# Attention over heads of 8 columns: operands of 24 rows in three row groups of the array

### What is the reference?

```python
def _L3_attn_ref(x, qkv_w, proj_w, proj_b):
    B, N, C = x.shape
    H = NUM_HEADS
    D = C // H
    scale = D ** (-0.5)
    qkv = (x @ qkv_w.T).reshape(B, N, 3, H, D).transpose(2, 0, 3, 1, 4)
    q, k, v = (qkv[0], qkv[1], qkv[2])
    attn = jnp.einsum('bhnd,bhmd->bhnm', q, k) * scale
    attn = jax.nn.softmax(attn, axis=-1)
    out = jnp.einsum('bhnm,bhmd->bhnd', attn, v)
    out = out.transpose(0, 2, 1, 3).reshape(B, N, C)
    return out @ proj_w.T + proj_b
```

### Which lines change?

For heads of 8 columns the three parts of a product stand one behind the other, so an operand has 24 rows. It is held three times: at rows 0 to 23 with the shift in row 24, for the scores; at rows 32 to 55 and at rows 64 to 87 for the maxima, which the two matmuls of a pair use in turn. A head is laid out by 18 transfers in place of 6. The clears before the attention are fewer. For heads of 32 columns all stays as it was.

```diff
--- before.py
+++ after.py
@@ -1001,7 +1001,14 @@
     return hd if hd == COL else hd + 1
 
 
-SPLIT_ROWS, MAX_ROW = slice(0, 96), 96
+class Operand:
+
+
+    def __init__(self, first, between, parts, hd):
+        self.first, self.between, self.parts = first, between, parts
+        self.products = slice(first, first + between * (parts - 1) + hd)
+        self.shifted = slice(first, first + between * parts + 1)
+        self.shift = first + between * parts
 
 
 class Projected:
@@ -1019,8 +1026,13 @@
         self.QC, self.QW = QC, -(-NQ // QC) * QC
 
         self.bufs = 2 if hd == COL else 3
-        self.QS = [sb(f"QS{i}", [MAX_ROW + 1, self.QW], F32R) for i in range(self.bufs)]
-        self.KS = [sb(f"KS{i}", [MAX_ROW + 1, NPAD], F32R) for i in range(self.bufs)]
+        self.for_scores = Operand(0, hd, 3, hd)
+        self.for_maxima = [self.for_scores] if hd == COL else [Operand(first, hd, 3, hd) for first in (32, 64)]
+        self.held = [self.for_scores] if hd == COL else [self.for_scores, *self.for_maxima]
+        top = self.held[-1].shift + (1 if hd == COL else 0)
+        self.QS = [sb(f"QS{i}", [top, self.QW], F32R) for i in range(self.bufs)]
+        self.KS = [sb(f"KS{i}", [top, NPAD], F32R) for i in range(self.bufs)]
+        self.layout_count = 6 * len(self.held)
         self.of = (queries, keys)
 
         self.blocks = [(x, j, h) for x in (1, 0) for j in range(self.of[x][0].blocks) for h in range(HALVES)]
@@ -1048,11 +1060,10 @@
 
         at = slice(self.hd * (u % self.per), self.hd * (u % self.per + 1))
         dst, n = (self.KS if x else self.QS)[u % self.bufs], self.N if x else self.NQ
-        for r, part in zip((0, 32, 64), (self.hi, self.lo, self.hi) if x else (self.hi, self.hi, self.lo)):
-            yield dst[r:r + self.hd, 0:n].bitcast(F32), part[x][at, :].bitcast(F32)
-
-
-LAYOUTS = 6
+        for operand in self.held:
+            for k, part in enumerate((self.hi, self.lo, self.hi) if x else (self.hi, self.hi, self.lo)):
+                r = operand.first + operand.between * k
+                yield dst[r:r + self.hd, 0:n].bitcast(F32), part[x][at, :].bitcast(F32)
 
 
 def prepare_attention(nc, core, name, hd, wq, wk, wv, taug, V, qk):
@@ -1075,13 +1086,10 @@
         block = ctx.enter_context(nc.Block())
         chunks = V[:, 0:HEADS * NCH * VN].rearrange("p (h n d) -> p h n d", h=HEADS, n=NCH)
         NJ = len(qk.blocks)
-        if hd == 32:
-            clears = [(x[0:MAX_ROW, qk.NQ:qk.QW].bitcast(F32), 0.0) for x in qk.QS]
-            clears += [(x[0:MAX_ROW + 1, N:NPAD].bitcast(F32), 0.0) for x in qk.KS]
-        else:
-            clears = [(x[0:MAX_ROW, :].bitcast(F32), 0.0) for x in qk.QS]
-            clears += [(x[0:MAX_ROW + 1, :].bitcast(F32), 0.0) for x in qk.KS]
-        clears += [(x[MAX_ROW:MAX_ROW + 1, 0:N].bitcast(F32), 1.0) for x in qk.KS]
+        clears = [(x[0:qk.for_maxima[-1].products.stop, qk.NQ:qk.QW].bitcast(F32), 0.0) for x in qk.QS if qk.QW > qk.NQ]
+        clears += [(x[qk.for_scores.shifted, N:NPAD].bitcast(F32), 0.0) for x in qk.KS]
+        shift = qk.for_scores.shift
+        clears += [(x[shift - shift % COL:shift + 1, 0:N].bitcast(F32), 1.0) for x in qk.KS]
 
         @block.sync
         def _(sp):
@@ -1095,7 +1103,7 @@
                 sp.wait_ge(lo_done, through)
                 for dst, part in qk.layouts(0, x):
                     sp.dma_start(dst, part).then_inc(laid_out, 16)
-            sp.wait_ge(laid_out, 16 * LAYOUTS)
+            sp.wait_ge(laid_out, 16 * qk.layout_count)
 
         @block.gpsimd
         def _(pool):
@@ -1320,7 +1329,7 @@
         def wait_layout(eng, u):
 
             if u >= 1:
-                eng.wait_ge(laid_out[u % qk.bufs], 16 * LAYOUTS * len(range(u % qk.bufs or qk.bufs, u + 1, qk.bufs)))
+                eng.wait_ge(laid_out[u % qk.bufs], 16 * qk.layout_count * len(range(u % qk.bufs or qk.bufs, u + 1, qk.bufs)))
 
         @block.gpsimd
         def _(pool):
@@ -1353,7 +1362,7 @@
                 u, (first, end) = k // steps, segments[k % steps]
                 sp.wait_ge(neg_done, k + 1)
                 for c in range(first, end):
-                    sp.dma_start(QS[u % qk.bufs][MAX_ROW:MAX_ROW + 1, QC * c:QC * (c + 1)].bitcast(F32),
+                    sp.dma_start(QS[u % qk.bufs][shift:shift + 1, QC * c:QC * (c + 1)].bitcast(F32),
                                  neg[0:QC, k % 2, c - first:c - first + 1].bitcast(F32)).then_inc(row_loaded[k % 2], 16)
 
             def lay_out(u, k):
@@ -1361,7 +1370,8 @@
                     sp.wait_ge(exp_done, NCH * steps * (u - qk.bufs + 1))
                 if u // qk.per >= 1:
                     sp.wait_ge(item_done, projects_of[u // qk.per][-1] + 1)
-                for dst, part_of in [*qk.layouts(u, 1), *qk.layouts(u, 0)][2 * k:2 * k + 2]:
+                per = qk.layout_count // 3
+                for dst, part_of in [*qk.layouts(u, 1), *qk.layouts(u, 0)][per * k:per * (k + 1)]:
                     sp.dma_start(dst, part_of).then_inc(laid_out[u % qk.bufs], 16)
 
             def store(g):
@@ -1436,8 +1446,8 @@
                     wait_layout(pe, u)
                 first, end = segments[what[0]]
                 for i, (c, kb) in enumerate(what[1]):
-
-                    mm = pe.matmul(psM[0:QC, bank + i, 0:KB], QS[u % qk.bufs][SPLIT_ROWS, QC * c:QC * (c + 1)], KS[u % qk.bufs][SPLIT_ROWS, KB * kb:KB * (kb + 1)],
+                    r = qk.for_maxima[i % len(qk.for_maxima)].products
+                    mm = pe.matmul(psM[0:QC, bank + i, 0:KB], QS[u % qk.bufs][r, QC * c:QC * (c + 1)], KS[u % qk.bufs][r, KB * kb:KB * (kb + 1)],
                                    start=True, stop=True)
                 mm.then_inc(max_ready, 1)
 
@@ -1450,7 +1460,7 @@
                     row_wait(pe, g)
                 if n >= RING:
                     pe.wait_ge(exp_done, n - RING + 1)
-                r = slice(0, MAX_ROW + 1)
+                r = qk.for_scores.shifted
                 pe.matmul(psS[:, n % RING, 0:TB], KS[u % qk.bufs][r, P * c:P * (c + 1)], QS[u % qk.bufs][r, TB * s:TB * (s + 1)],
                           start=True, stop=True).then_inc(s_ready, 1)
```

### What did one profiled run look like?

How to read it: one execution, slowest core, us unless ns; L and a number is a source line. 1 busy time by engine, 2 the same in 40 slices (tenths; PEclk the granted TensorE clock), 3 DMA queues, 4 the chain that set the end, 5 groups by cost and what they waited for, 6 DMA issues and landing times. The chain is left out here.

```text
span 2413.7 us, 46061 instructions; the slowest of 8 cores (2390.6 to 2413.7 us)
## 1 busy us (share of the span) xinstructions
PE 2113.2 (88%) x15663; PEld 1311.1 (54%) x15663; DVE 1612.8 (67%) x3990; ACT 1358.7 (56%) x3013; POOL 1149.1 (48%) x1039
## 2 busy tenths in 40 slices
PE   7799999358999999999999999999386996899984
PEld 3677777155555555555555555554145554455542
DVE  4688887446778777787877777785234662677842
ACT  2688888113665666666666666666122552366661
POOL 3112120001999999889999999999102003000000
PEclk9899999556999999999999999999675996699995
DMA  5222221202112122021212112010303000122101
GB/s 173 40 49 52 45 50 24 40 21 53 40 27 67 40 54 53 28 65 27 77 30 61 46 41 70 13 54 13 100 6 69 1 1 16 23 28 32 27 20 25
DMA packets 101009, 102.61 MB, mean 43 GB/s; under 512 B 71287, under 2 KB 89496, under 8 KB 97768
## 3 DMA queue, kind: packets, MB, share of 16 engines
q1 hardware_dynamic: 100776, 99.67, 18.3%
HBM read 44.37 MB, written 26.63 MB: 29 GB/s over the span
## 5 line engine op out<-in xcount | busy, mean ns | idle before, releaser
L1574 DVE TENSOR_REDUCE a_part_max<-a_psM 128x1 f32<-128x448 f32 (+1 forms) x1600 | 983.9, 673 | 302.9 <-PE a_psM L1440 302.0
L1547 ACT ACTIVATE a_prob<-a_psS 128x448 f32<-128x448 f32 (+1 forms) x1800 | 821.7, 540 | 363.9 <-PE a_psS L1454 358.8
L1440 PE MATMUL a_psM<-a_KS,a_QS 96*128 96x448 f32 (+1 forms) x1792 | 660.4, 390 | 26.5 <-DVE a_part_max L1574 14.0
L1454 PE MATMUL a_psS<-a_QS,a_KS 97*128 97x448 f32 (+1 forms) x1800 | 674.3, 391 | 9.9 <-DMA a_QS<-a_neg 4.0
L1348 POOL TENSOR_TENSOR a_sums<-a_sums,a_prob 128x448 f32<-128x448 f32 x448 | 522.2, 1166 | 64.2
L1348 POOL TENSOR_TENSOR a_sums<-a_prob 128x448 f32<-128x448 f32 x448 | 511.4, 1161 | 34.8 <-ACT a_prob L1547 34.8
L1454 PEld LDWEIGHTS a_psS<-a_QS,a_KS 97*128 97x128 f32 x1800 | 338.5, 190 | 267.7 <-ACT a_prob L1547 142.8
L1440 PEld LDWEIGHTS a_psM<-a_KS,a_QS 96*128 96x128 f32 (+1 forms) x1792 | 335.4, 191 | 118.4 <-DVE a_part_max L1574 75.8
L1469 PE MATMUL a_psO<-a_prob,a_V 128*32 128x448 f32 (+1 forms) x3456 | 398.7, 543 | 0.0
L525 ACT ACTIVATE na_S<-na_S,na_low 112x280 f32<-112x280 f32 x448 | 223.2, 524 | 39.1 <-DVE na_low L557 36.9
L459 PE MATMUL na_psT<-ident,na_S 112*100 112x112 f32 (+1 forms) x1344 | 201.8, 262 | 15.0 <-ACT na_probT L513 12.3
(11 more groups left out here) (290 smaller groups left out, 1930.0 us busy)
## 6 DMA issues: line engine op xcount, KB each, us to landing
scratch_a_part<-a_O SPq DMA_DIRECT2D x56, 224.0 KB
a_sides<-scratch_a_part SPq DMA_DIRECT2D x8, 1568.0 KB, 8.4
scratch_na_qk<-room SPq DMA_DIRECT2D x14, 448.0 KB, 2.6
na_QS<-scratch_na_qk SPq DMA_DIRECT2D x64, 98.0 KB
na_KS<-scratch_na_qk SPq DMA_DIRECT2D x64, 98.0 KB
a_KS<-a_k_hi SPq DMA_DIRECT2D x16, 392.0 KB
a_QS<-a_q_hi SPq DMA_DIRECT2D x16, 392.0 KB
scratch_a_den<-a_D SPq DMA_DIRECT2D x224, 1.8 KB
```

The lines of the kernel that those rows point to most:

```text
L1440: mm = pe.matmul(psM[0:QC, bank + i, 0:KB], QS[u % qk.bufs][SPLIT_ROWS, QC * c:QC * (c + 1)], KS[u % qk.bufs][SPLIT_ROWS, KB * kb:KB * (kb ...
L1454: pe.matmul(psS[:, n % RING, 0:TB], KS[u % qk.bufs][r, P * c:P * (c + 1)], QS[u % qk.bufs][r, TB * s:TB * (s + 1)], start=True, stop=True) ...
L1547: act.activation(prob[:, n % PROBS, :], psS[:, n % RING, 0:TB], ACT.Exp, scale=scale).then_inc(exp_done, 1)
L1574: dve.tensor_reduce(part_max[0:QC, seg[0] % 2, at:at + len(pairs)], psM[0:QC, bank:bank + len(pairs), 0:KB], AX.X, ALU.max).then_inc(item_ ...
```

### How fast was the old version?

| what | us |
|---|---|
| time, median of 3 runs | 2418.15 |
| lowest and highest | 2417.98, 2554.44 |
| the profiled execution, its own time | 2415.52 |
| its span in the trace (slowest core) | 2413.7 |
| spans of the 8 cores | 2390.6 to 2413.7 |
| TensorE busy | 2113.2 |
| VectorE busy | 1612.8 |
| ScalarE busy | 1358.7 |
| GpSimd busy | 1149.1 |

### What was predicted before the run?

TensorE set the pace before; with row groups overlapping, VectorE would limit steps while layouts delayed the row of shifts. 40 + 25 + 4 - 10 = 59 us, less a little for overlapping transfers, gave 2470 us, range 2385 to 2515.

### Did it help?

Run time went up by 6.3%.

The changed kernel takes 2572.39 us (median of 10 runs, lowest 2562.97) against 2418.46 us for the kernel before, measured beside it. In some executions of either kernel the cores of one die have a lower clock and take longer (up to 2693.03 and 2554.44 us); without these the ratio is 1.0626, 95% interval 1.0607 to 1.0646. The profiled execution has a span of 2573.8 us against 2413.7.

The account below looks back on a forecast made before the run.

Parts of the forecast that it names:

- the main mechanism: Attention of 8-column heads: 18 layout transfers instead of 6 delay the row of shifts on its queue; 8 us more a head.
- the delay behind the transfers: Second step of a head: its scores begin some 27 us after the head's start instead of 17.
- every duration was taken at the clock of before: Attention of 8-column heads: step and head times built on the earlier profile's durations, 14 us a step; no clock change named.
- six transfers of 7.1 us to 21.3 us: Layouts of one head on the queue: eighteen transfers take 21.3 us, in proportion to six in 7.1 us.
- 27 us from a head's row load to the end of its layouts: One head: second-step scores begin at 27 us, then 14 us follow, so 41 us a head instead of 33.3.
- 8 us more in each of five heads: The five heads that lay out one head ahead: 41 us each instead of 33.3, 40 us in all.
- 25 us in the first: First head, laying out two: layouts take 42.5 us instead of 14, about 25 us more net of the faster step.
- the forecast of 40 for five heads: The five heads that lay out one head ahead: 8 us more in each, 40 us together.
- the preparation: Before the attention: loses perhaps 4 us, longer layouts set against clears that shrink.
- the expected gain: Each of 16 attention steps: row groups overlap, VectorE limits, 14 us instead of 16.6; at most some 40 us gained.
- the last two heads, forecast to win 10 us: Last two heads of the attention: they lay out nothing, keep the faster step and win 10 us.
- a way to 2378 us: Whole attention: added transfers hide, row groups overlap, the whole 40 us stay; 2378 us, no chance of its own given.

### Why was the prediction wrong?

The forecast was 2470 us, 52 us slower; measured were 154 us more. The direction and the main mechanism, transfers that hold up the row of shifts, were right. Two steps failed: the delay behind the transfers was taken too short, and every duration was taken at the clock of before, which fell.

**The main cause.** The change makes 18 layout transfers a head in place of 6, on the in-order queue that also has to load the row of negated maxima without which the next scores can't begin. In the changed kernel that row was ready at 2228.8 us and its load was issued at 2244.79, and TensorE stood idle for 12.5 us; before, it waited 0.95 us at that place. Such waits come to 83.3 us before scores (3.4 us before the change), and 14.0 us more before maxima for a layout. Adding 12 transfers a head to the old matmuls, which read 96 and 97 rows (below: the wide kernel with 18 transfers), took the kernel from 2418 to 2552.6 us; making the change without them gave 2485.0 us instead of 2572.4 (that run left out the later heads' copies and took all maxima from those of the first head).

**The queue, mis-sized.** The prediction scaled six transfers of 7.1 us to 21.3 us and counted 27 us from a head's row load to the end of its layouts, from where the next scores were to follow; so 8 us more in each of five heads and 25 us in the first. In the changed kernel the next scores began 36.3 us after the row load. The layouts took 23.4 us and not 21.3, and they began 6.5 us after the row load and not 5.6. Behind them came 3.2 us with the store of the result, its landing and the loads back before the next row load was issued, and then 3.2 us more until the first score could use the row. These last two terms the 27 left out, though before the change the first had been 4.5 us and the second 3.2, where other matmuls covered all but 0.95 of it. Together the delay is about 45 of the 53 us by which the forecast of 40 for five heads fell short of the measured 93.0. The first head cost 34.8 against 25, the preparation 5.6 against 4. That there was no slack shows in the run of the wide kernel whose 12 added transfers moved only 16 columns: 8 us more of issue in a head, and about 72 us more in the time.

**Where the expected gain went.** The prediction had a step fall from 16.6 to 14 us because scores and maxima would stream side by side in three row groups. They do: in the changed kernel's TensorE timeline a score and a pair of maxima start at the same moment.

```profile
2150.80 0.44 PE L1464 MATMUL a_psS<-a_QS,a_KS 25*128 25x392 f32 x1
2150.80 0.46 PE L1450 MATMUL a_psM<-a_KS,a_QS 24*112 24x448 f32 x2
2151.08 0.34 PE L1464 MATMUL a_psS<-a_QS,a_KS 25*128 25x392 f32 x1
```

The Trainium skill, TensorEngine Tiling (Array Packing), section Tiling Modes, says that different tiles can load weights and multiply in parallel; the trace agrees. With narrow operands and no added transfers, three groups took 2485 us and one group 2522 us, so the overlap was worth 37 us even there.

What failed here is the step that took every duration at the clock of before. With 24 and 25 rows the granted clock fell to 0.50, 1.2 GHz, although TensorE was busy for 80 of 80 us at the end of the stage; with the same work on 96 and 97 rows it had been 1.00. At half clock a step of the last heads takes about 20 us and not 14: the last two heads, forecast to win 10 us, lost 17.5. These 27.5 us of the 102 us between forecast and measurement go to the clock and not to the transfers, as the wide kernel with the same 18 transfers took 67.5 us there, as much as before the change (67.7), against 85.2. In the five heads before them the second step took 18.8 us and not 14, from row load to row load. Of these 4.8 us 3.2 are the wait for the row counted above; the other 1.6, some 8 us over five heads, are the expected gain that didn't come. That is no loss against wide matmuls: the wide kernel with 18 transfers took 18.8 us in these steps too. The isolating pair: 24 rows in a single operand with six transfers took 2522.2 us at a clock of 0.52 to 0.71; the same 24 filled rows read together with 72 rows of zeros took 2420.1 us at a clock of 1.00.

The Trainium skill, TensorE: Matmul & The Clock Gate, Part 1, describes two states, 1.2 GHz after idleness and 2.4 GHz after sustained work, set by how busy the engine was. The trace agrees where TensorE waited: the wide kernel with 18 transfers shows 0.67 in a stretch with 4.2 us of work in 20, and 1.00 in one with 19.9. It differs for the narrow matmuls, which kept TensorE busy all the time and had 0.50; by that rule they would have run at 1.00, and the measurement decides.

**How the two add up.** The transfers alone cost 135 us, the narrow groups alone 67, both 154 and not 202. A first step that waits for its row anyway loses next to nothing further by slow matmuls, as 33.1 us of queue are longer than 20 us of matmuls. And after a long wait the wide kernel has a low clock too: after the one that ended at 2247.46 it was 0.50 from 2248 to 2252 us, with TensorE busy for all 4 us, 0.90 in the next 4 us and 1.00 then. So, given the 18 transfers, the change is only 20 us slower than the wide kernel, and the last two heads make 17.7 of these. The waits behind the transfers are the larger part of the outcome, and without them the change would still have lost 67 us, with the clock at 0.50.

**The other side.** The prediction also named a way to 2378 us, 40 us faster than before: the added transfers hide, and the row groups overlap at the clock of before. They did overlap, but the transfers didn't hide and the clock fell.

### What carries over to other kernels?

Before adding transfers to an in-order queue, walk that queue from one urgent item to the next and add up everything in between; compare when the urgent data is ready with when its load is issued, because that gap is the slack, and here it was less than nothing. In the attention of heads of 8 columns the clock was full only while the matmuls read the rows of zeros too: before narrowing operands to fill row groups, measure one narrow operand alone and look at the granted clock, not only at the busy time. Here three packed groups at half clock gave less (2485 us) than wide matmuls at full clock (2418 us).

### What did the runs show of the hardware?

The granted clock of a fully busy TensorE depended on the rows its matmuls read: 1.00 with 96 and 97 rows, 72 of which were zero; 0.52 to 0.71 with 24 and 25 rows in one group; 0.50 for 260 us on end with the same in three groups. The rest of the work in the stage was the same, the weighting of values on 128 rows included, and it slowed with them (831 instead of 506 ns for one in the changed kernel). Whether the rows alone do it, or their alternation with matmuls on all 128 rows, stays open.

How long a layout transfer held the queue at its issue went by what was issued ahead of it more than by its own size. Mostly the first two of a burst took 0.7 us and the third 1.0; from the fourth on it was 1.9 to 2.1 us, up to and including the second transfer behind the last full one of K (8 rows, 98 KB in all), and 0.62 us after that. Before the change the two long ones were transfers of Q of 24.5 KB; where the added transfers moved only 16 columns, two of these took 1.99 and 1.94 us and the other ten 0.62. Six transfers had two long ones and 18 had eight, so the proportion that the prediction took, 21.3 us, was close to the measured 23.4 without being the rule. What makes the long ones wait was not tried.
